# One-hot rows in four comparisons, and loads, stores and constant rows at other places of steps 0 to 2

## The chip, the cores and the metric

One Trainium2 chip, one core. The metric is the device time of one execution in microseconds (us), taken by the hardware; lower is better.

## What is computed

A layer on x of 16 sequences x 256 tokens x 128 features: a layer normalisation, causal attention with 16 heads of 8 and a position bias, and a mixture of 8 experts that gates the attention's output. Cut to what matters:

```
xn = layernorm(x)
s  = attention(xn)                        # LoRA projections, bias, causal softmax, output projection
expert = argmax(xn @ Wr + br)             # one expert for each of the 4096 tokens
for i in range(8):
    h   = relu((xn * (expert == i)) @ W1[i] + b1[i])
    out = out + h @ W2[i] + b2[i]         # a token of another expert adds relu(b1[i]) @ W2[i] + b2[i]
x + s * silu(out)
```

What the seven other experts add to a token is a row that depends on its expert alone. The kernel computes these constant rows once.

## The kernel before

It is written by hand, queue by queue: TensorE (PE), VectorE (DVE), ScalarE (ACT), GpSimd (POOL) and SyncE (SP, which only issues DMAs) each run an instruction list in order and meet at semaphores. Attention goes in 16 steps, one for each batch `i`. A step has six groups `g` = 0 to 5, (i, g), with eleven units of scores in all: two in each group, one in the last. For each unit PE computes the scores of batch i and, for batch i + 2, the same scores in another order; DVE takes the row maxima of the latter (`unit_max`, L784) and ACT the exponentials of the former (L729). In between PE projects the queries and keys of batch i + 4 (`project`, g = 1), turns the maxima of batch i + 1 (g = 2), projects its values (g = 3), and multiplies probabilities with values in bursts (L1293). The queries and keys are cut into bf16 parts that SP writes into a stack in SBUF (`store_both`, `store_q`, `store_k`); batch i + 3 is stored during step i, each store after a wait for its part, and PE waits for a batch's stores before its first use (`stack_ready`).

In steps 0 to 2 the routing is worked in between: logits, argmax, counts, and each token's place in a list sorted by expert. `tile_onehot` (L941) builds one-hot tile numbers on DVE, `tile_numbers` (L520) multiplies them on POOL with token numbers, and `row_onehot(c)` (L945 to L950) builds on DVE, for eight token tiles at a time, the one-hot of the row inside a tile. `slot_tokens` (L1203) multiplies both on PE in (2, 3) and so inverts the list; the row numbers that come out start the gathers (`fetch_rows`) on POOL. From (3, 2) on, 39 tiles of 128 tokens go through their experts on PE between the units of attention (`hidden` L1328, `output` L1336) until step 13.

The expert weights are loaded by eight DMAs of 512 KB (`load_expert`), the normalised rows are kept in device memory by four stores of 512 KB (`keep_rows`), from which the gathers read; all are issued by SP, and stand in its list at the places in `EXPERT_AT` and `KEEP_ROWS_AT`. `constant_rows` (L1350, L1352, at `CROW_AT`) needs all eight loads; `spread_rows` (L1359, at `CROW_SPREAD_AT`) copies its result to the eight experts, through two banks that ACT empties. Both write banks of the four that DVE's work shares in a fixed rotation (`bank_uses`): a use waits until the use four places before it has been read. The warm-up matmuls (L1128) do no work.

SP waits in order too: at (i, 0) it clears rows of a batch's stack once ACT has read the last unit of the step before (L400), at (i, 3) it loads the maxima of batch i + 1 (L411) once ACT has copied them.

Of the kernel before, what the change touches and what calls it, by code (L numbers as in the profile page):

```python
# [28 lines left out]
ALU = mybir.AluOpType  # L29
# [3 lines left out]
P = 128  # L33
# [48 lines left out]
NG = len(GROUPS)  # L82
# [19 lines left out]
TURN_AT = {PLACES[4 * q - 2]: q for q in range(2, QUADS)} | {ROWS_PLACE: 0, divmod(TURNS[4] - 1, NG): 1}  # L102
FETCH_AT = {divmod(ROWS_TURN - 4 + t, NG): (t,) for t in range(12)}
FETCH_AT |= {divmod(TURNS[4 * (t // 4) - 2] - (7, 6, 4, 3)[t % 4], NG): (t,) for t in range(12, SLOT_TILES)}
EXPERT_AT = {(0, g): g for g in range(NG)} | {(1, 1): 6, (1, 2): 7}
KEEP_ROWS_AT = {(0, 1): 0, (0, 2): 1, (0, 4): 2, (1, 2): 3}
K_ON_ACT = 2
CROW_AT = (1, 4)
CROW_SPREAD_AT = (1, 5)
FIRST_WEIGHTS_AT = (3, 0)  # L110


# [29 lines left out]
def bank_uses():  # L142
# [18 lines left out]
    for i in range(NB):  # L161
        for g, units in enumerate(GROUPS):
# [18 lines left out]
            if (i, g) == IDS_AT:  # L181
                vec.append(("ids",))
            if (i, g) == CROW_AT:
                vec.append(("crow",))
            if (i, g) == CROW_SPREAD_AT:
                vec += [("crow", 0), ("crow", 1)]
# [14 lines left out]
def program(nc, x, w_dense, lora, br, b1, w_experts, const_f32, const_bf16, const_rows, zero_rows, out):  # L201
# [14 lines left out]
    with ctx:  # L216
        def sb(name, shape, dt=F32):
            return ctx.enter_context(nc.sbuf_tensor(name, shape, dt))

        def sem(name):  # L220
            return ctx.enter_context(nc.semaphore(name))
# [24 lines left out]
        iota_row = cb[:, 2 * BLK + 2 * P + 2 * (NT + 1) * E + 2:]  # L246
# [33 lines left out]
        r32 = sb("r32", [P, 6, NT])  # L280
# [35 lines left out]
        row_hot = w_flat[:, 0:NT * P // 2].bitcast(BF16).rearrange("p (n m) -> p n m", m=P)  # L316
# [16 lines left out]
        S = {n: sem(n) for n in names}  # L333
# [36 lines left out]
        def store_k(eng, b, part):  # L370

            eng.wait_ge(S[f"part{part + 1}_done"], b + 1)
            for c in PLACES_K[part]:
                eng.dma_start(k_all[c::ROW_STEP, b % STACKS], parts[:, b % PART_BUFS, part, 1]).then_inc(S[f"q{part + 1}_out{b % PART_BUFS}"], 16)
# [10 lines left out]
        def _(sp):  # L385
# [27 lines left out]
            def keep_rows(c):  # L413

                if c == 0:
                    sp.wait_ge(S["xn_vec"], len(NORM_VEC))
                    sp.wait_ge(S["xn_act"], len(NORM_ACT))
                sp.wait_ge(S["xn_pool"], len([n for n in NORM_POOL if n < 8 * (c + 1)]))
                sp.dma_start(xn_tiles[:, 8 * c:8 * (c + 1), :], xn_all[:, 8 * c:8 * (c + 1), :]).then_inc(S["rows_kept"], 16)
# [15 lines left out]
            def load_expert(e):  # L435
                sp.dma_start(w_all[:, e, 0:NB1], w_experts[e]).then_inc(S["experts_in"], 16)
# [15 lines left out]
            for i in range(NB):  # L452
                for g in range(NG):
# [13 lines left out]
                    if i > 0 and g == TURN_MAX + 2 and i + 3 < NB:  # L467
                        store_q(sp, i + 3, 2)
                        store_k(sp, i + 3, 2)
                    if (i, g) in EXPERT_AT:  # L470
                        load_expert(EXPERT_AT[i, g])
                    if (i, g) in KEEP_ROWS_AT:
                        keep_rows(KEEP_ROWS_AT[i, g])
                    if (i, g) in LOAD_AT:
# [124 lines left out]
        def _(act):  # L599
# [52 lines left out]
            def counts():  # L652
                bank, emptied = wait_act_full(act, "counts")
                act.activation(tile_counts[:, :, :], bank[:, 0:2].unsqueeze(2).to_broadcast([P, 2, P]), ACT.Copy).then_inc(emptied, 1)
# [58 lines left out]
            def keep_crow():  # L713
                bank, emptied = wait_vec_full(act, "crow")
                act.activation(crow_sb[:, :], bank[:, 0:D], ACT.Copy).then_inc(emptied, 1)

            def spread_crow(h):
                bank, emptied = wait_vec_full(act, "crow", h)
                act.activation(w_all[:, 4 * h:4 * h + 4, CROW:WB], bank[:, :].rearrange("p (e d) -> p e d", d=D), ACT.Copy).then_inc(emptied, 1)

            for i in range(NB):
                for g, units in enumerate(GROUPS):
# [24 lines left out]
                    if (i, g) == COUNT_AT:  # L747
                        counts()
                    if (i, g) == CROW_AT:
                        keep_crow()  # L750
                    if (i, g) == CROW_SPREAD_AT:
                        spread_crow(0)
# [11 lines left out]
        def _(dve):  # L764
# [9 lines left out]
            def moments(c, n0, n1):  # L774

                dve.wait_ge(S[f"x_in{c}"], 16)
                for n in range(n0, n1):
                    last = dve.bn_stats(stats[:, n, :], x_all[:, n, :])
                return last
# [57 lines left out]
            for n in range(2):  # L837
                last = dve.scalar_tensor_tensor(w_eff[:, n, :], pv_bank[:, n * P:(n + 1) * P], LORA_SCALE, w_raw[:, n, :], ALU.mult, ALU.add)
# [106 lines left out]
            def row_onehot(c):  # L945

                dve.wait_ge(S["later_in"], 16)
                for n in range(8 * c, 8 * (c + 1)):
                    last = dve.tensor_scalar(row_hot[:, n, :], iota_row, r32[:, 5, n:n + 1], None, ALU.is_equal)  # L949
                last.then_inc(S["row_hot_done"], 1)  # L950

            def keep_ids():

# [17 lines left out]
            for b in range(2):  # L971
                for u in range(NU):
                    if b == 0 or not STATISTICS_FIRST <= u < STATISTICS_FIRST + 3:
                        unit_max(b, u)
                    for n in MOMENTS_FIRST.get((b, u), ()):
                        last = moments(1 + n // 8, n, n + 1)
# [65 lines left out]
            for i in range(NB):  # L1042
                for g, units in enumerate(GROUPS):
# [27 lines left out]
                    if (i, g) in ROW_HOT_AT:  # L1071
                        row_onehot(ROW_HOT_AT[i, g])
# [15 lines left out]
                    if (i, g) in GATED_AT:  # L1088
                        c = GATED_AT[i, g]
# [18 lines left out]
        def _(pe):  # L1108
# [86 lines left out]
            def slot_tokens():  # L1195


                pe.wait_ge(S["tile_hot_done"], 1)
                bank, full = begin_vec("ids")
                for n in range(NT):  # L1200
                    if n % 8 == 0:
                        pe.wait_ge(S["row_hot_done"], n // 8 + 1)
                    last = pe.matmul(bank[:, 0:2 * SLOT_ROWS], row_hot[:, n, :], tile_hot[:, n].rearrange("p c h -> p (c h)"),  # L1203
                                     start=(n == 0), stop=(n == NT - 1))
                last.then_inc(full, 1)
# [134 lines left out]
            def constant_rows():  # L1340


                pe.wait_ge(S["experts_in"], 16 * E)
                pe.wait_ge(S["b1_cols_done"], NC_H)
                pe.wait_ge(S["b1_pad"], 1)
                bank, full = begin_vec("crow")
                for e in range(E):
                    for c in range(NC_H):
                        chunk = NC_H * e + c
                        pe.matmul(bank[32 * c:32 * c + 32, 0:D], b1_flat[:, E * chunk:E * chunk + 32], w_all[:, e, W2 + c * D:W2 + (c + 1) * D],  # L1350
                                  start=(e == 0), stop=(e == E - 1 and c > 0), skip_group_check=True)
                pe.matmul(bank[0:32, 0:D], ones_f[0:E, 0:32], b2_sb, start=False, stop=True, skip_group_check=True).then_inc(full, 1)  # L1352

            def spread_rows(h):

                wait_vec_emptied(pe, "crow")
                bank, full = begin_vec("crow", h)
                for e in range(4):
                    last = pe.matmul(bank[:, e * D:(e + 1) * D], own_row[:, 4 * h + e:4 * h + e + 1].to_broadcast([P, P]), crow_sb[:, :],  # L1359
                                     start=(e == 0), stop=True, skip_group_check=True)  # L1360
                last.then_inc(full, 1)
# [32 lines left out]
            for i in range(NB):  # L1394
                for g, units in enumerate(GROUPS):
# [22 lines left out]
                    if (i, g) == IDS_AT:  # L1418
                        slot_tokens()
                    if (i, g) == CROW_AT:  # L1420
                        constant_rows()
                    if (i, g) == CROW_SPREAD_AT:
                        spread_rows(0)
# [97 lines left out]
```

## Time and profile before

| | us |
|---|---|
| median of 3 runs | 303.68 (302.49 to 304.88) |
| the profiled execution | 303.73 |
| its span, first to last instruction | 301.9 |

Busy shares of the span: PE 92%, DVE 74%, ACT 64%, POOL 44%. Steps 0 to 2 run from about 39.7 to 87 us, the tiles of the experts from about 97 to 268 us.

A line of a timeline gives start and duration of an instruction, or of a run of neighbours of one line (xcount), and in brackets how long its engine stood idle before it and whose end it waited for. PE's starts and ends overlap: matmuls are pipelined. `w_slots` is the memory that the one-hots share with the experts' weights.

### The profile page before, as it was taken

Reading aid. Unit: us, or ns where it says so; the run is one execution under the profiler, and the core shown is the slowest. Engines: PE = TensorE matmul, PEld = TensorE weight load, DVE = VectorE, ACT = ScalarE, POOL = GpSimd, SP = SyncE. Lnnn points to the kernel's source line nnn. Section 1 sums busy time; section 2 is a strip of 40 time slices with the busy share of each in tenths; the row PEclk is TensorE's granted clock in tenths of the full one; section 3 lists DMA queues with packets and bytes.
Section 4 is the critical chain, followed back from the end, with each engine's and each line's share of the span. In section 5 each row is a group of like instructions: output and inputs, shape, how many; then the busy total and the mean of one; then the engine's idle time right before and its main releaser. Section 6 shows DMA issues by size and latency. Waiting matters only on the chain.

```text
span 301.9 us, 12904 instructions
## 1 busy us (share of the span) xinstructions
PE 277.6 (92%) x5234; PEld 212.1 (70%) x5234; DVE 224.5 (74%) x512; ACT 192.8 (64%) x347; POOL 133.9 (44%) x210
## 2 busy tenths in 40 slices
PE   8999999799679979899999999999999999979972
PEld 3557558667456868788788888888788788867641
DVE  4787997889987565585775858676586867685996
ACT  3334254465548757768787877768687686638970
POOL 4173291115146366555656656555565433251000
PEclk9999999989999999999999999999999999999997
DMA  4899469671124141231414223142423314106533
GB/s 133 213 245 204 113 214 358 199 233 51 50 57 123 47 111 50 75 82 52 126 55 118 63 67 99 51 116 60 119 50 83 72 41 109 43 28 191 172 99 112
DMA packets 46810, 33.87 MB, mean 112 GB/s; under 512 B 5048, under 2 KB 44216, under 8 KB 46624
## 3 DMA queue, kind: packets, MB, share of 16 engines
q1 hardware_dynamic: 42520, 26.80, 32.0%
q0 software_dynamic: 2496, 5.12, 6.2%
q10 hardware_dynamic: 1736, 1.14, 1.6%
q8 instruction: 42, 0.69, 1.0%
q14 instruction: 16, 0.13, 0.2%
HBM read 13.17 MB, written 6.75 MB: 66 GB/s over the span
## 4 chain that ended last, share of the span: by engine, by line
PE 72%; DVE 18%; issue 5%; DMA 2%; SPq 1%; ACT 1%; POOL 1%; ACTq 0%; DVEq 0%; POOLq 0%
PE bank L1328 14%; PE bank L1336 12%; PE bank L1293 12%; PE bank L1241 11%; PE bank L1154 4%; DVE row_max L784 4%; PE bank L1249 3%; PE bank L1312 3%; PE bank L1221 3%; PE bank L1161 2%; DVE w_slots L949 2%; PE bank L1170 2%; PE bank L1320 2%; DVE xn_all L1035 2%; DVE xn_all L1029 1%
## 5 line engine op out<-in xcount | busy, mean ns | idle before, releaser
L784 DVE TENSOR_REDUCE row_max<-bank 128x2 f32<-128x512 f32 (+3 forms) x176 | 106.2, 626 | 30.8 <-PE bank L1229 28.3
L729 ACT ACTIVATE probs<-bank 128x512 f32<-128x512 f32 (+1 forms) x176 | 90.2, 558 | 51.1 <-PE bank L1249 48.6
L1241 PE MATMUL bank<-qk_stack 64*64 64x64 bf16 (+3 forms) x1024 | 61.0, 235 | 6.2 <-ACT probs L729 2.9
L1221 PE MATMUL bank<-qk_stack 64*64 64x64 bf16 (+3 forms) x1024 | 61.7, 236 | 0.8 <-DMA qk_stack<-parts 0.5
L528 POOL DMA_INDIRECT expert_rows<-y_slot,token_of x39 | 38.6, 989 | 41.4 <-PE bank L1328 27.5
L514 POOL DMA_INDIRECT xs_slot<-normalised_rows,from_row x39 | 39.0, 999 | 40.0 <-PE bank L1249 34.4
L1293 PE MATMUL bank<-probs,v_diag 128*32 128x64 f32 (+3 forms) x1024 | 48.3, 308 | 1.9 <-issue 1.2
L1241 PEld LDWEIGHTS bank<-qk_stack 64*64 64x64 bf16 x1024 | 34.0, 106 | 22.4 <-issue 8.6
L1328 PE MATMUL bank<-xsT_slot,w_slots 128*128 128x128 f32 x312 | 45.2, 285 | 3.2 <-issue 3.2
L711 ACT ACTIVATE w_slots<-w_all 128x1156 f32 x39 | 45.5, 1167 | 3.7 <-issue 2.9
L1017 DVE TENSOR_TENSOR hT<-bank,w_slots 128x512 f32<-128x512 f32 x39 | 26.9, 689 | 24.1 <-PE bank L1328 21.5
L1249 PE MATMUL bank<-cb 64*64 64x128 bf16 (+2 forms) x352 | 43.3, 241 | 0.0
L1229 PE MATMUL bank<-cb 64*64 64x128 bf16 (+2 forms) x352 | 43.2, 241 | 0.0
L1328 PEld LDWEIGHTS bank<-xsT_slot,w_slots 128*128 128x128 f32 x312 | 38.2, 191 | 6.2 <-issue 4.4
L1336 PE MATMUL bank<-w_slots,hT 128*128 128x128 f32 x312 | 41.3, 275 | 0.2 <-issue 0.2
L1336 PEld LDWEIGHTS bank<-w_slots,hT 128*128 128x128 f32 x312 | 38.0, 192 | 0.4 <-issue 0.3
L1221 PEld LDWEIGHTS bank<-qk_stack 64*64 64x64 bf16 x1024 | 33.6, 106 | 5.9 <-issue 4.7
L1293 PEld LDWEIGHTS bank<-probs,v_diag 128*32 128x32 f32 x1024 | 26.0, 110 | 14.2 <-issue 4.0
L501 POOL TENSOR_TENSOR parts<-rem,parts 128x512 bf16<-128x512 f32 x15 | 17.5, 1164 | 20.9 <-ACT parts L629 20.7
L1128 PE MATMUL bank<-zeros 128*128 128x512 bf16 x60 | 18.8, 421 | 2.3 <-DVE rem L828 1.2
L1249 PEld LDWEIGHTS bank<-cb 64*64 64x64 bf16 x352 | 19.8, 107 | 0.1
L1229 PEld LDWEIGHTS bank<-cb 64*64 64x64 bf16 x352 | 19.6, 107 | 0.0
(130 smaller groups left out, 343.8 us busy)
## 6 DMA issues: line engine op xcount, KB each, us to landing
qk_stack<-parts SPq DMA_DIRECT2D x120, 64.0 KB
qk_stack<-parts SPq DMA_DIRECT2D x32, 128.0 KB
w_all<-w_experts SPq DMA_DIRECT2D x8, 512.0 KB, 5.8
normalised_rows<-xn_all SPq DMA_DIRECT2D x4, 512.0 KB, 6.7
xn_all<-expert_rows SPq DMA_DIRECT2D x8, 256.0 KB, 4.7
out<-xn_all SPq DMA_DIRECT2D x7, 256.0 KB, 2.3
x_all<-x SPq DMA_DIRECT2D x3, 512.0 KB, 6.0
xs_slot<-normalised_rows,from_row POOLq DMA_INDIRECT x39
```

The costliest lines, as they stand in the source:

```text
L514: pool.indirect_dma_start(xs_slot[:, q % 2, t % 4, :], None, xn_dram[:, :], bass.IndirectOffsetOnAxis(from_row[:, t:t + 1], axis=0)).then_ ...
L528: pool.indirect_dma_start(y_dram[:, :], bass.IndirectOffsetOnAxis(token_of[:, t:t + 1], axis=0), y_slot[:, t % 3, :], None).then_inc(S[f"y ...
L711: act.activation(w_slot[t % 3], w_all[:, bass.ds(e, 1), :].rearrange("p o f -> p (o f)"), ACT.Copy).then_inc(S["w_done"], 1)
L729: act.activation(probs[:, m % PROBS, 0:w], bank[:, 0:w], ACT.Exp).then_inc(emptied, 1)
L784: dve.tensor_reduce(row_max[b % 2][:, n, pairs[0]:pairs[-1] + 1], bank[:, 0:ln_u * len(pairs)].rearrange("p (c k) -> p c k", k=ln_u), AX.X ...
L1221: pe.matmul(bank[to, c * ln_u:(c + 1) * ln_u], q[rows, p, n * BLK:(n + 1) * BLK], k[rows, p, 0:(n + 1) * BLK], start=(c == 0), stop=False, ...
L1229: last = pe.matmul(bank[to, 0:ln_u * len(pairs)].rearrange("p (c k) -> p c k", k=ln_u)[:, :, n * BLK:], ident_b[rows, rows], mask_qk[rows] ...
L1241: pe.matmul(bank[rows, c * ln_u:(c + 1) * ln_u], k[rows, p, kb * BLK:(kb + 1) * BLK], q[rows, p, kb * BLK:], start=(c == 0), stop=False, s ...
L1249: last = pe.matmul(bank[rows, 0:ln_u * len(pairs)].rearrange("p (c k) -> p c k", k=ln_u)[:, :, 0:BLK], ident_b[rows, rows], mask_kq[rows]. ...
L1293: last = pe.matmul(pv_bank[32 * j:32 * j + 32, half * T + kb * BLK:(half + 1) * T], v_diag[b % 2][:, kb, p, :], probs[:, (b * NU + w) % PR ...
L1328: last = pe.matmul(bank[:, c * P:(c + 1) * P], w_slot[t % 3][:, c * P:(c + 1) * P], xsT_slot[:, t // 4 % 2, t % 4, :], start=(c == 0), sto ...
L1336: last = pe.matmul(bank[:, 0:D], hT[:, t % 2, c, :], w_slot[t % 3][:, W2 + c * D:W2 + (c + 1) * D], start=(c == 0), stop=(c == NC_H - 1))
```

## The change

The 32 comparisons of `row_onehot`, each of one tile's row numbers against 0 to 127, become four, each over eight tiles with both operands broadcast. The expert loads, which stood one in each group of step 0 and two in step 1, go to every other group or so of steps 0 and 1, the last at (1, 5); the four stores of rows go to (0, 2), (0, 4), (1, 2) and (2, 0). The constant rows move from (1, 4) to (2, 1) and their spreading from (1, 5) to (2, 2); with them the rotation of the banks changes there.

```diff
-EXPERT_AT = {(0, g): g for g in range(NG)} | {(1, 1): 6, (1, 2): 7}
-KEEP_ROWS_AT = {(0, 1): 0, (0, 2): 1, (0, 4): 2, (1, 2): 3}
+EXPERT_AT = {(0, 1): 0, (0, 3): 1, (0, 5): 2, (1, 0): 3, (1, 1): 4, (1, 3): 5, (1, 4): 6, (1, 5): 7}
+KEEP_ROWS_AT = {(0, 2): 0, (0, 4): 1, (1, 2): 2, (2, 0): 3}
 K_ON_ACT = 2
-CROW_AT = (1, 4)
-CROW_SPREAD_AT = (1, 5)
+CROW_AT = (2, 1)
+CROW_SPREAD_AT = (2, 2)
...
             def row_onehot(c):
 
                 dve.wait_ge(S["later_in"], 16)
-                for n in range(8 * c, 8 * (c + 1)):
-                    last = dve.tensor_scalar(row_hot[:, n, :], iota_row, r32[:, 5, n:n + 1], None, ALU.is_equal)
-                last.then_inc(S["row_hot_done"], 1)
+                hot = [P, 8, P]
+                dve.tensor_tensor(row_hot[:, 8 * c:8 * (c + 1), :], iota_row.unsqueeze(1).to_broadcast(hot),
+                                  r32[:, 5, 8 * c:8 * (c + 1)].unsqueeze(2).to_broadcast(hot), ALU.is_equal).then_inc(S["row_hot_done"], 1)
```

## Rows read from the trace of the kernel before

**Rows 1.** The page, part 4: shares of the span in the chain that ended last.
```profile
PE 72%; DVE 18%; issue 5%; DMA 2%; SPq 1%; ACT 1%; POOL 1%; ACTq 0%; DVEq 0%; POOLq 0%
```

**Rows 2.** Timeline of DVE, 66 to 84 us (start, duration, line, operation, tiles, count).
```profile
67.96 1.48 DVE L941 TENSOR_TENSOR w_slots<-cf,r 128x1280 bf16<-128x1280 f32 x1
...
70.65 3.01 DVE L949 TENSOR_SCALAR w_slots<-cb,r 128x128 bf16<-128x128 bf16 x8
...
74.77 1.38 DVE L949 TENSOR_SCALAR w_slots<-cb,r 128x128 bf16<-128x128 bf16 x8
...
77.53 0.62 DVE L784 TENSOR_REDUCE row_max<-bank 128x2 f32<-128x512 f32 x1
...
79.70 0.68 DVE L828 TENSOR_TENSOR rem<-bank,parts 128x512 f32<-128x512 f32 x1
...
81.57 1.97 DVE L949 TENSOR_SCALAR w_slots<-cb,r 128x128 bf16<-128x128 bf16 x8
```

**Rows 3.** Timeline of PE, 67 to 84 us.
```profile
67.08 1.95 PE L1350 MATMUL bank<-w_all,b_cols 128*32 128x128 f32 x64
68.97 0.40 PE L1352 MATMUL bank<-hT,cf 8*32 8x128 f32 x2
...
69.89 2.05 PE L1359 MATMUL bank<-crow_sb,cf 128*128 128x128 f32 x16
...
75.37 0.27 PE L1241 MATMUL bank<-qk_stack 64*64 64x192 bf16 x2
...
77.41 0.27 PE L1241 MATMUL bank<-qk_stack 64*64 64x192 bf16 x2 [1.62 <-DVE row_max L784]
...
78.86 0.27 PE L1241 MATMUL bank<-qk_stack 64*64 64x192 bf16 x2
...
80.44 0.60 PE L1128 MATMUL bank<-zeros 128*128 128x512 bf16 x2 [1.17 <-DVE rem L828]
...
81.99 1.03 PE L1203 MATMUL bank<-w_slots 128*128 128x80 bf16 x24
83.60 0.46 PE L1203 MATMUL bank<-w_slots 128*128 128x80 bf16 x8 [0.58 <-DVE w_slots L949]
```

**Rows 4.** Timeline of POOL, 20 to 98 us.
```profile
37.32 6.94 POOL L504 TENSOR_SCALAR xn_all<-x_all,rstd,nmr 128x128 f32<-128x128 f32 x16 [5.88 <-DVE nmr L817]
...
70.11 2.34 POOL L520 TENSOR_TENSOR w_slots<-w_slots,cf 128x1280 bf16<-128x1280 bf16 x1 [6.88 <-DVE w_slots L943]
...
81.20 1.16 POOL L501 TENSOR_TENSOR parts<-rem,parts 128x512 bf16<-128x512 f32 x1 [6.93 <-ACT parts L629]
```

**Rows 5.** Line 949 alone, 70 to 73 us (duration in ns: min/median/max).
```profile
L949 DVE TENSOR_SCALAR w_slots<-cb,r x5: 243/245/1851, 70.6 to 72.9; 128x128 bf16<-128x128 bf16 x5
```

**Rows 6.** Groups by line and shape, DVE (count, busy us, mean ns, idle before).
```profile
L901 DVE TENSOR_TENSOR onehot_b<-cf,r 128x256 bf16<-128x256 f32 x1 | 0.4, 425 | 0.0
...
L862 DVE SCALAR_TENSOR_TENSOR nmax_rem<-row_max,nmax 128x32 f32<-128x32 f32 x2 | 0.4, 194 | 0.1
```

**Rows 7.** Timeline of SP's DMA issues, 36 to 100 us.
```profile
62.79 0.63 SPq L411 DMA_DIRECT2D qk_stack<-nmaxT  x1
...
70.68 0.64 SPq L400 DMA_DIRECT2D qk_stack<-zero_rows  x1
```

**Rows 8.** The tensor w_experts: its issues (ns, min/median/max) and landings (us).
```profile
L436 SPq DMA_DIRECT2D w_all<-w_experts x8: 432/814/1378, 39.2 to 59.9; - x8
...
DMA to landing us min/median/max: 3.9/5.8/8.4
```

**Rows 9.** Windows: length, busy us of PE, PEld, DVE, ACT, POOL; clock; DMA, GB/s.
```profile
57.40:59.50 2.10, 0.55 (x14) 0.34 (x14) 2.03 (x6) 1.45 (x3) 0.00 (x0) 1.00 0.54 141
59.50:63.00 3.50, 3.41 (x41) 1.82 (x41) 3.02 (x8) 1.52 (x4) 0.92 (x1) 0.51 0.75 243
63.20:88.70 25.50, 21.44 (x570) 15.61 (x563) 24.92 (x76) 13.75 (x29) 7.13 (x10) 1.00 0.27 75
75.80:77.40 1.60, 0.00 (x0) 0.00 (x0) 1.60 (x6) 0.65 (x2) 0.00 (x0) 1.00 0.47 127
```

## What the change was expected to do

> **What bounds the kernel now.** I read the page first, then the chain of waits over the first 125 us, then the timelines of the five queues between 36 and 98 us, since every edit lies in steps 0 to 2 (about 39.7 to 87 us). The page's chain goes through TensorE (PE) for 72% and through VectorE (DVE) for 18% [rows 1]. The DVE share matters here: from 63.2 to 88.7 us DVE is busy nearly throughout [rows 9], while PE stands still three times in step 2, for 1.62, 1.17 and 0.58 us, and each time the name behind the arrow is a DVE instruction; the last of them is the comparison of L949 itself [rows 3]. So in the end of step 1 and in step 2 DVE sets the pace. After step 3 has begun the tiles of the experts fill PE, and a microsecond lost or won at 87 us should come out at the end.
>
> The loads are not on that path. DMA has 2% of the chain [rows 1], and PE's idle time in steps 0 to 2 ends on DVE or ScalarE, never on a transfer. Spreading them can therefore give nothing directly; it can only make something late.
>
> **Part 1, the comparisons.** Thirty-two go, four come. What the old ones cost: an undisturbed group of eight takes 1.38 us; the groups at 70.65 and 81.57 take 3.01 and 1.97 [rows 2]. The excess of the first is one instruction of 1851 ns where most take 245 [rows 5]. It begins while GpSimd's (POOL's) product over the tile one-hot, L520, runs from 70.11 to 72.45, and it ends with it; the group at 81.57 likewise meets a POOL subtraction that ends at 82.36 [rows 4].
>
> No row shows the new instruction: 1024 elements, one bf16 and one float operand, both from SBUF and broadcast. Nearest are the same comparison of 256 elements, 425 ns [rows 6], and of 1280, 1.48 us [rows 2]; the line between them gives 1.2 us. The bounds are those two rows, 0.43 and 1.48. Taking 1.2, the two undisturbed groups (74.77, and the next) save 0.17 us each.
>
> For the first group the question is whether the broadcast form too is held up by POOL. It arrives at 70.65 with L520 running until 72.45. The nearest row, the same line at the same place against the same POOL instruction, was held to the end. A row against it: a two-operand DVE instruction, L862, took 194 ns [rows 6] in the middle of POOL's sixteen normalisations [rows 4], as if free; but those are 128 elements each, and L520 has 1280. I take the hold: start 72.45, end 73.65, against 73.66 now (70.65 + 3.01). The largest piece of the saving is then gone. The same for the last group, whose 0.6 us of waiting would stay.
>
> The Trainium skill, page "SBUF — State Buffer", section "Who interferes with whom", speaks against the change here: a VectorE instruction with two SBUF inputs contends with a GpSimd instruction that reads SBUF, and the second to be issued blocks until the first is done. By that rule the first group ends at 73.65 as above; without it at 71.85. No row of this trace shows it for a broadcast comparison.
>
> **Part 2, the constant rows.** In step 1 they take PE from 67.08 to 69.37 (2.29 us) and from 69.89 for 2.05 us [rows 3], 4.3 us together. There they cost little: DVE is busy with the one-hots. Taken out, PE reaches the eleventh unit of step 1 and then step 2 earlier and stops, because the projection in (2,1) needs the bank of the first maximum of batch 4, which DVE reads only after the first comparisons. From 67.1 to 74.3 PE has five units and one burst of 0.8 us left. (A unit alone, that of 78.86, takes 0.41 us with the tail of its last matmul: the next starts at 80.44 after 1.17 idle [rows 3]. Between neighbours I take 0.3.) That is 2.3 us of work in 7.2.
>
> In step 2 the same 4.3 us meet about 3.4 us of idle. Walk along PE in (2,1) to (2,3), under the hold. The projection ends at 75.37, as now [rows 3]. Constant rows: 77.66. Unit 4, 0.3: 77.96. Unit 5 needs DVE's maximum at 77.53, which ends 0.17 earlier than now, 77.98 [rows 2]; from unit 5 to the end of the turned maxima 78.86 - 77.41 = 1.45 [rows 3]: 79.43. The spread needs the bank that the remainder at 79.70 empties; that ends at 80.38 - 0.34 = 80.04 [rows 2]. Spread 2.05: 82.09. Unit 6, 0.3; warm-up, unit 7 and values, 81.99 - 80.44 = 1.55; the 32 matmuls of the slot numbers, 1.03 + 0.46 [rows 3]: 85.43. Now they end at 83.60 + 0.46 = 84.06. That is 1.37 later; the tails of the matmuls that I added overlap a little, so 1.3. DVE's last comparison, at about 83.2, is no longer what they wait for: the bound has moved from DVE to PE. What follows waits for these numbers (row ids, gathers, tile numbers) or is PE's own work, so 1.3 us go to the end.
>
> **The clock.** From 57.4 to 59.5 us PE was busy for 0.55 of 2.1 us; from 59.5 to 63.0 the granted clock was 0.51, the lower level of 1.2 GHz. An idle stretch of 1.6 us at 75.8 left it at 1.00 [rows 9]. The 4.9 us of idle between 67.1 and 74.3 are more like the first, so I expect a fall. Its price lies between nothing (over before the projection) and half of 3.5 us, 1.75; I take the middle, 0.9.
>
> **Part 3, the queue of SP.** Three loads of 512 KB now stand behind the maxima's load of 62.79 [rows 7], the first ahead of two 64 KB stores of batch 4. A load takes SP 0.81 us (0.43 to 1.38) and lands after 5.8 us (3.9 to 8.4) [rows 8]. The last of them is issued at about 66.5 and lands at 72.3, at worst at 74.9; the constant rows ask at 75.4. The stores of batch 4, behind one load, land before about 72.7 by the worst row; under the hold DVE doesn't ask for step 2 before 73.6. The last store of rows moves to step 2, behind the clearing now at 70.68 [rows 7] and five stores. With unit 10 of step 1 done 2 us earlier on ScalarE, that clearing starts near 68.4, the store at 72.6, and even at the worst load's 8.4 us it lands at 81, before the first gather, which has to wait for the slot numbers. All this is priced at nothing: the cover is that PE and DVE are late themselves. Without it each microsecond of lateness is one on PE. What these moves relieve, the stretch up to 55 us, has no DMA wait to lose.
>
> **The sum.** The profiled execution took 303.73 us (span 301.9 and 1.8 around it), against a median of 303.68. 303.73 + 0.0 (comparisons held) + 1.3 (PE in step 2) + 0.9 (clock) = 305.9.
>
> **The rivals.**
> Held, but no fall of the clock: 305.0. For it: the idle at 75.8 without a fall. Against: nearly 5 us of idle now. Chance 0.18.
>
> Not held by POOL. The first group ends at 71.85, so PE's walk starts 1.8 us earlier: projection 73.57, constant rows 75.86, unit 4 76.16, unit 5 to 77.65, remainder 78.24, spread 80.3, slot numbers 83.6, 0.4 before now: 303.3. At 0.43 us per comparison it is 302.5. PE's idle gap shrinks to about 1.5 us, so no fall. For it: L862 [rows 6]. Chance 0.23.
>
> Late loads. If the last expert load lands more than 8.9 us after its issue, past 75.4, the constant rows wait, and with them everything behind them on PE; 2 us over gives 307.9. For it: three loads in a row. Against: no load took more than 8.4 [rows 8]. Chance 0.08.
>
> The other way, all the idle of step 2 goes (3.4 us), because the constant rows fit wholly under waits that remain: 300.3. Against: the walk, in which PE is the later of the two. Chance 0.05.
>
> **How the numbers follow.** Forecast 305.9, chance 0.46; its own range is 305.0 to 306.8. The range 302.7 to 307.0 takes in the unheld case but for its end, and leaves out most of the late loads. About 1% (3 us) is what a measurement of this kernel can tell from no change. Faster by over 1% is the last rival and a little more, 0.06. Slower by over 1% (beyond 306.7) is the late loads and the upper end of the clock's price, 0.13. The rest, 0.81, is the same.
>
> **What would show it.** Right: a first L949 instruction of some 3 us that begins near 70.65 and ends with L520 plus 1.2; PE idle for about 3 us before the projection of batch 6; PE without a gap from it to the slot numbers; these ending near 85.4 or, with a clock of 0.5 in the rows around 75, later; the expert loads in nobody's wait. Wrong: a first comparison of 1.2 us (unheld); a wait of the constant rows on DMA (late loads); or an end of the slot numbers that moves by other than the whole time does, which would mean that the tiles' stage is not bound by PE alone.

## The result, and the profile after

The changed kernel takes 306.36 us (median of 30), the kernel before 304.93 (median of 30): a ratio of 1.0054, 95% interval 1.0032 to 1.0075, or 1.0 to 2.3 us more. The ratios leave out executions in a slower state that some of them show, so they differ a little from the quotient of the medians. The kernel is slower by less than 1%, as forecast in sign and size: 303.73 to 305.9 was 1.0071. The profiled execution took 304.75 us with a span of 302.9; it is one of the quicker ones, 1.6 us below the median.

The chain that ended last (page, part 4, shares of the span) answers to [rows 1]:

```profile
PE 78%; DVE 13%; issue 4%; ACT 1%; SPq 1%; DMA 1%; POOL 1%; DVEq 0%; POOLq 0%; ACTq 0%
```

DVE went from 18% to 13% and PE from 72% to 78%. The chain itself, in order of time (start, duration, what), shows where the stretch in question changed hands. Before, it leaves DVE only at the end of the last comparison:

```profile
81.64 1.91 DVE w_slots L949 x8
...
83.60 0.46 PE bank L1203 x8
```

After, it leaves DVE ten microseconds sooner, behind the maximum at 73.00, and stays on PE to the slot numbers:

```profile
73.00 0.61 DVE row_max L784
73.61 0.04 issue
73.65 1.13 PE bank L1154 x4
74.78 3.47 PE bank L1350 x64
```

The timeline of DVE answers to [rows 2]:

```profile
70.02 2.98 DVE L949 TENSOR_TENSOR w_slots<-cb,r 128x1024 bf16<-128x1024 bf16 x1
...
74.12 1.21 DVE L949 TENSOR_TENSOR w_slots<-cb,r 128x1024 bf16<-128x1024 bf16 x1
...
77.58 1.21 DVE L949 TENSOR_TENSOR w_slots<-cb,r 128x1024 bf16<-128x1024 bf16 x1
...
80.59 1.19 DVE L949 TENSOR_TENSOR w_slots<-cb,r 128x1024 bf16<-128x1024 bf16 x1
```

and that of POOL to [rows 4]:

```profile
69.58 2.34 POOL L520 TENSOR_TENSOR w_slots<-w_slots,cf 128x1280 bf16<-128x1280 bf16 x1 [6.66 <-DVE w_slots L943]
71.89 1.26 POOL L547 TENSOR_SCALAR nmax<-row_max 128x32 bf16<-128x32 f32 x1
...
80.59 2.21 POOL L501 TENSOR_TENSOR parts<-rem,parts 128x512 bf16<-128x512 f32 x1 [5.12 <-ACT parts L629]
```

Three free comparisons take 1.2 us each. The first takes 2.98 and ends at 73.00, 1.08 after L520. Read the two views together: at 71.89 POOL's L547, which takes 0.3 us elsewhere, takes 1.26, because now DVE is ahead; and at 80.59 both start together, DVE is free and POOL's subtraction takes 2.21 instead of 1.16 [rows 4]. In each of these meetings one of the two waits until the other is done.

The timeline of PE answers to [rows 3]:

```profile
67.61 0.30 PE L1241 MATMUL bank<-qk_stack 64*64 64x256 bf16 x2 [0.40 <-DMA qk_stack<-parts]
...
71.93 0.24 PE L1249 MATMUL bank<-cb 64*64 64x128 bf16 x2 [1.36 <-issue]
...
73.65 1.13 PE L1154 MATMUL bank<-xnT_all,w_eff 128*128 128x256 f32 x4 [1.47 <-DVE row_max L784]
74.71 3.54 PE L1350 MATMUL bank<-w_all,b_cols 128*32 128x128 f32 x64
78.18 0.44 PE L1352 MATMUL bank<-hT,cf 8*32 8x128 f32 x2
...
80.22 2.05 PE L1359 MATMUL bank<-crow_sb,cf 128*128 128x128 f32 x16
...
84.04 1.32 PE L1203 MATMUL bank<-w_slots 128*128 128x80 bf16 x32
```

and two windows (columns as in [rows 9]):

```profile
67.10:73.70 6.60, 2.76 (x85) 1.92 (x81) 6.56 (x7) 2.88 (x5) 3.95 (x4) 1.00 0.61 193
74.90:78.20 3.30, 3.30 (x65) 2.92 (x57) 3.30 (x7) 0.52 (x1) 0.57 (x1) 0.50 0.45 116
```

PE stands still for 3.8 of the 6.6 us before the projection, in four pauses of which none is longer than 1.47 us. (For one of them, 1.36 us, the profile shows no releaser; the projection had to wait for DVE's maximum at 72.92 through that time in any case.) Then the clock is at 0.50, 1.2 GHz, and the 64 matmuls of the constant rows take 3.54 us where they took 1.95. From 73.65 to the end of the slot numbers PE has no gap, and all 32 matmuls of L1203 run in one piece: they no longer wait for a comparison.

### The profile page after: what moved, and what is told of

The parts are those of the page before. It is cut to its first block, busy times and chain, and to the rows that moved or that the text cites. A ratio compares the mean times of both kernels' runs of the same rounds, so it can differ in the third digit from the quotient of the medians.

```text
span 302.9 us, 12876 instructions
## 1 busy us (share of the span) xinstructions
PE 279.3 (92%) x5234; PEld 214.4 (71%) x5234; DVE 224.4 (74%) x484; ACT 193.3 (64%) x347; POOL 136.2 (45%) x210
## 3 DMA queue, kind: packets, MB, share of 16 engines
q10 hardware_dynamic: 1736, 1.14, 1.6%
## 4 chain that ended last, share of the span: by engine, by line
PE 78%; DVE 13%; issue 4%; ACT 1%; SPq 1%; DMA 1%; POOL 1%; DVEq 0%; POOLq 0%; ACTq 0%
PE bank L1328 14%; PE bank L1293 12%; PE bank L1241 12%; PE bank L1336 12%; PE bank L1154 5%; PE bank L1249 4%; DVE row_max L784 3%; PE bank L1128 3%; PE bank L1312 3%; PE bank L1161 3%; PE bank L1221 2%; PE bank L1170 2%; PE bank L1320 2%; PE bank L1147 1%; PE bank L1350 1%
## 5 line engine op out<-in xcount | busy, mean ns | idle before, releaser
L1328 PE MATMUL bank<-xsT_slot,w_slots 128*128 128x128 f32 x312 | 45.5, 286 | 2.6 <-issue 2.6
L1328 PEld LDWEIGHTS bank<-xsT_slot,w_slots 128*128 128x128 f32 x312 | 38.3, 191 | 4.9 <-issue 2.8
L501 POOL TENSOR_TENSOR parts<-rem,parts 128x512 bf16<-128x512 f32 x15 | 18.5, 1235 | 19.1 <-ACT parts L629 18.9
L1249 PEld LDWEIGHTS bank<-cb 64*64 64x64 bf16 x352 | 20.1, 108 | 1.5 <-issue 1.5
L1154 PE MATMUL bank<-xnT_all,w_eff 128*128 128x256 f32 x64 | 17.8, 403 | 1.8 <-DVE row_max L784 1.5
```

The costliest lines, as they stand in the source:

```text
L1249: last = pe.matmul(bank[rows, 0:ln_u * len(pairs)].rearrange("p (c k) -> p c k", k=ln_u)[:, :, 0:BLK], ident_b[rows, rows], mask_kq[rows]. ...
L1328: last = pe.matmul(bank[:, c * P:(c + 1) * P], w_slot[t % 3][:, c * P:(c + 1) * P], xsT_slot[:, t // 4 % 2, t % 4, :], start=(c == 0), sto ...
```

## The experiments

Executions of one kernel spread by several us, so beside each ratio, which is to the kernel before measured along with that run, stands a stretch of the profiled execution: from the start of L933 on DVE, one of the last steps of the routing, the same in all kernels, to the end of the slot numbers (L1203) on PE. Each stretch is that of one execution; the two profiles of the changed kernel differ by 1.02 us.

| kernel | L933 starts | L1203 ends | stretch | against before | ratio to before (95%) |
|---|---|---|---|---|---|
| before | 66.12 | 84.06 | 17.94 | | |
| changed | 65.58 | 85.36 | 19.78 | +1.84 | 1.0054 (1.0032 to 1.0075) |
| changed, again | 66.98 | 87.78 | 20.80 | +2.86 | 1.0104 (1.0065 to 1.0143) |
| comparisons alone | 66.02 | 83.41 | 17.39 | -0.55 | 0.9977 (0.9946 to 1.0008) |
| constant rows alone | 65.97 | 87.07 | 21.10 | +3.16 | 1.0059 (1.0021 to 1.0097) |
| loads and stores alone | 65.87 | 89.51 | 23.64 | +5.70 | 1.0209 (1.0166 to 1.0251) |
| changed, swapped | 65.84 | 83.73 | 17.89 | -0.05 | 0.9980 (0.9957 to 1.0004) |
| changed, warm-up | 65.87 | 84.95 | 19.08 | +1.14 | 1.0004 (0.9969 to 1.0039) |
| changed, POOL twice | 66.07 | 86.99 | 20.92 | +2.98 | 1.0060 (1.0026 to 1.0095) |
| comparisons alone, swapped | 66.10 | 82.48 | 16.38 | -1.56 | 0.9951 (0.9920 to 0.9983) |

**The comparisons alone.** The kernel before, with only this edit (shortened):

```diff
-                for n in range(8 * c, 8 * (c + 1)):
-                    last = dve.tensor_scalar(row_hot[:, n, :], iota_row, r32[:, 5, n:n + 1], None, ALU.is_equal)
+                dve.tensor_tensor(row_hot[:, 8 * c:8 * (c + 1), :], ...)     # as in the change
```

> Only the comparisons are changed; loads, stores and constant rows stay as before. Theory (the first broadcast comparison is held by POOL's product L520, and the other engine is held where DVE comes first): the first L949 takes about 2.9 us and ends with L520 plus 1.1; the second and third save 0.17 us each against the old groups; the last, if it starts no later than POOL's L501, takes 1.2 us and saves 0.6. DVE still sets the pace, so the slot numbers end 0.4 to 0.9 us earlier than in the kernel before, and the time falls by 0.4 to 0.9 us (ratio 0.997 to 0.999). Rival A (no hold): first L949 1.2 us, time down by 2.5 us (ratio 0.992). Rival B (the comparisons cause the loss of the changed kernel): time up by 1 us or more (ratio 1.004).

Timelines of DVE and then of POOL:

```profile
70.55 2.89 DVE L949 TENSOR_TENSOR w_slots<-cb,r 128x1024 bf16<-128x1024 bf16 x1
...
81.03 1.87 DVE L949 TENSOR_TENSOR w_slots<-cb,r 128x1024 bf16<-128x1024 bf16 x1
```

```profile
70.02 2.34 POOL L520 TENSOR_TENSOR w_slots<-w_slots,cf 128x1280 bf16<-128x1280 bf16 x1 [6.89 <-DVE w_slots L943]
...
80.65 1.16 POOL L501 TENSOR_TENSOR parts<-rem,parts 128x512 bf16<-128x512 f32 x1 [4.73 <-ACT parts L629]
```

The stretch is 0.55 us shorter, as the hold wants it; the rival without a hold wanted 2.5. The time, 0.9977, can't be told from 1 by its interval, but it excludes both rivals. Here POOL was first at 80.65, and DVE's last comparison waits: 1.87 instead of 1.2, ending at 82.90, 1.1 after POOL. In the second profile of the changed kernel the same two instructions met the other way round: DVE came first, at 82.40, and POOL's subtraction, begun at 83.01, took 1.62 us instead of 1.16. So the order of arrival decides, not the kind of instruction.

**The constant rows alone.** 

```diff
-CROW_AT = (1, 4)
-CROW_SPREAD_AT = (1, 5)
+CROW_AT = (2, 1)
+CROW_SPREAD_AT = (2, 2)
```

> Only the constant rows are moved, to (2, 1) and (2, 2); 32 comparisons, loads and stores as before. Theory (PE has too little idle time in step 2 and loses the higher clock in the idle stretch that opens ahead of it): PE idle for 2 to 3 us before the projection of batch 6, a granted clock of about 0.5 somewhere between 73 and 79 us, PE without a gap to the slot numbers, these 1.3 to 2.6 us later than in the kernel before; time up by as much (ratio 1.004 to 1.009). Rival A (it is the clock's fall that costs, the place alone nothing): up by 0.9 and only where the clock is low. Rival B (the loads' new places cause the loss): no change (ratio 1.000).

Timeline of PE:

```profile
74.15 2.08 PE L1154 MATMUL bank<-xnT_all,w_eff 128*128 128x256 f32 x4 [3.15 <-DVE row_max L784]
76.16 3.64 PE L1350 MATMUL bank<-w_all,b_cols 128*32 128x128 f32 x64
```

This one edit brings a loss as large as that of the changed kernel's first measurement, 1.0059 against 1.0054. PE is idle for 3.15 us, the projection takes 2.08 us instead of 1.13 and the constant rows 3.64 instead of 1.95; from 74.1 to 80.3 the granted clock is 0.51. The new comparisons and loads are not needed for it. This run doesn't separate the place from the clock (rival A); the warm-up below does.

**The loads and stores alone.** 

```diff
-EXPERT_AT = {(0, g): g for g in range(NG)} | {(1, 1): 6, (1, 2): 7}
-KEEP_ROWS_AT = {(0, 1): 0, (0, 2): 1, (0, 4): 2, (1, 2): 3}
+EXPERT_AT = {(0, 1): 0, (0, 3): 1, (0, 5): 2, (1, 0): 3, (1, 1): 4, (1, 3): 5, (1, 4): 6, (1, 5): 7}
+KEEP_ROWS_AT = {(0, 2): 0, (0, 4): 1, (1, 2): 2, (2, 0): 3}
```

> Only the places of the loads and of the stores of rows are changed; the constant rows stay at (1, 4) and therefore ask for all eight loads at about 67 us. Theory (the new places by themselves win nothing, because no engine waits for a DMA up to 55 us, and the last load lands near 70 us): PE waits for w_experts 3 us before L1350, the first comparison starts about 3 us later but was held until 72.4 anyway, so the time rises by about 2 us (ratio 1.005 to 1.008). Rival (spreading relieves the DMA rings and that helps): PE waits as much, but steps 0 and 1 are shorter by 1 us or more ahead of 67 us, and the time rises by less than 1 us or falls.

Timeline of PE:

```profile
71.69 3.64 PE L1350 MATMUL bank<-w_all,b_cols 128*32 128x128 f32 x64 [4.78 <-DMA w_all<-w_experts]
```

and of DVE:

```profile
76.64 0.69 DVE L784 TENSOR_REDUCE row_max<-bank 128x8 f32<-128x512 f32 x1 [6.85 <-PE bank L1229]
```

The direction was right, the size wrong by a factor of three: 6.3 us (1.0209 of 303.36) against 2. Three things were missed. The wait is 4.78 us, not 3. The clock falls in it, so L1350 takes 3.64. And the last unit of step 1 stands behind the constant rows on PE, so DVE, which waits for that unit's maximum, starts its first comparison at 77.25, long after the hold. Steps 0 and 1 are no shorter ahead of it: L933 starts at 65.87 against 66.12. That is the rival's refutation, and it explains why the change moves the constant rows at all: with these loads they can't start before 71.7. In the changed kernel they start at 74.71, so about 3 us of lateness were still covered.

**The changed kernel, swapped.** The first row comparison stands ahead of the tile one-hot on DVE:

```diff
-ROW_HOT_AT = {(1, 5): 0, ...}
+ROW_HOT_AT = {(1, 4): 0, ...}
...
-                    if (i, g) == TILE_HOT_AT:
-                        tile_onehot()
                     if (i, g) in ROW_HOT_AT:
                         row_onehot(ROW_HOT_AT[i, g])
+                    if (i, g) == TILE_HOT_AT:
+                        tile_onehot()
```

> The changed kernel, but the first row comparison stands ahead of the tile one-hot (L941) in DVE's order, so that POOL's L520 starts after it and then runs beside maxima that read PSUM. Theory (the hold of the first comparison costs 1.8 us, and with it the idle stretch that lowers the clock): first L949 1.2 us; the second starts at once or is held for 0.5 us; the projection of batch 6 starts 1.5 to 1.9 us earlier than in the changed kernel, the slot numbers end 1.1 us earlier, or 2 us if the clock stays up; ratio to the kernel before 0.997 to 1.002. Rival (PE is bound in step 2 by the constant rows alone, whatever DVE does): slot numbers as in the changed kernel, ratio 1.005.

Timelines of DVE, then of PE:

```profile
67.69 1.22 DVE L949 TENSOR_TENSOR w_slots<-cb,r 128x1024 bf16<-128x1024 bf16 x1
...
72.61 1.78 DVE L949 TENSOR_TENSOR w_slots<-cb,r 128x1024 bf16<-128x1024 bf16 x1
```

```profile
72.15 1.13 PE L1154 MATMUL bank<-xnT_all,w_eff 128*128 128x256 f32 x4
73.21 1.95 PE L1350 MATMUL bank<-w_all,b_cols 128*32 128x128 f32 x64
...
78.61 2.02 PE L1359 MATMUL bank<-crow_sb,cf 128*128 128x128 f32 x16 [0.63 <-DVE rem L828]
...
82.41 1.32 PE L1203 MATMUL bank<-w_slots 128*128 128x80 bf16 x32
```

The first comparison is free (1.22), the second held for 0.57. The projection starts 1.5 us earlier than in the changed kernel and at the full clock, and the stretch falls by 1.89 us, to that of the kernel before. The loss is gone without moving the constant rows back. The rival is refuted in its numbers, but not wholly in its thought: the new places still have a price. The 32 matmuls of L1203 run in one piece here too, behind the spread rows, and the last run below, with the same swap and the old places, ends the slot numbers 1.51 us sooner on the common stretch (16.38). What the swap takes away is the hold of the first comparison and the clock's fall.

**The clock.** Twelve warm-up matmuls in that idle stretch, and, on the same chip, the changed kernel once more:

```diff
-WARM_SCORES = {(1, 9): 1, (2, 7): 2}
+WARM_SCORES = {(1, 9): 1, (2, 3): 12, (2, 7): 2}
```

> The changed kernel with twelve warm-up matmuls (0.22 us each) ahead of the fourth unit of step 2, in the idle stretch of PE before the projection of batch 6. Theory (the lower clock in the constant rows costs 0.9 us): the granted clock stays at 1.00 through 79 us, L1350 takes 1.9 instead of 3.5 us, the slot numbers end 0.9 us earlier than in the changed kernel; ratio to the kernel before 1.000 to 1.004. Rival (the constant rows wait for DVE's remainder of batch 6 either way, so the clock costs nothing): L1350 1.9 us, slot numbers end as in the changed kernel, ratio 1.005.

> The changed kernel once more, for a comparison with the next ones on the same chip. Ratio 1.003 to 1.008, slot numbers near 85.4 us. Both theories expect the same here.

Timeline of PE with the warm-up:

```profile
70.44 2.76 PE L1128 MATMUL bank<-zeros 128*128 128x512 bf16 x12 [0.55 <-DVE row_max L784]
...
73.94 1.13 PE L1154 MATMUL bank<-xnT_all,w_eff 128*128 128x256 f32 x4 [0.34 <-DVE row_max L784]
75.00 1.95 PE L1350 MATMUL bank<-w_all,b_cols 128*32 128x128 f32 x64
...
79.83 2.02 PE L1359 MATMUL bank<-crow_sb,cf 128*128 128x128 f32 x16 [0.64 <-DVE rem L828]
...
83.63 1.32 PE L1203 MATMUL bank<-w_slots 128*128 128x80 bf16 x32
```

and, of the changed kernel again:

```profile
75.06 2.08 PE L1154 MATMUL bank<-xnT_all,w_eff 128*128 128x256 f32 x4 [3.03 <-DVE row_max L784]
77.06 3.64 PE L1350 MATMUL bank<-w_all,b_cols 128*32 128x128 f32 x64
```

With the clock up the constant rows take 1.95 us, and PE then waits 0.64 us for the remainder, the wait of the prediction's walk. The stretch is 19.08: 0.70 less than in the first profile of the changed kernel and 1.72 less than in the second. So it is not the first part of the constant rows that costs where the clock stays up, but the spreading (2.02 us), which can't start before that remainder. The clock's price is not one number. In the first profile it fell after the projection had passed; in the second the projection too ran at the lower level. As a time the warm-up brings the kernel from 1.0104 to 1.0004, two intervals that don't overlap; that is more than the 0.7 to 1.7 us of the stretch explain, and the rest is not settled (the last section names a source of spread). Against the first measurement of the changed kernel, 1.0054, the intervals overlap.

**POOL's product twice.** In the changed kernel, a second product, into spare memory and ahead of the real one:

```diff
                 pool.wait_ge(S["tile_place_done"], 1)
+                pool.tensor_tensor(spare_hot, tile_hot[:, :, 1, :], tile_ids.unsqueeze(2).to_broadcast([P, NT, SLOT_ROWS]), ALU.mult)
                 pool.tensor_tensor(tile_hot[:, :, 1, :], ...)
```

> The changed kernel with POOL's product L520 done twice, once into spare memory. Theory (the first broadcast comparison is held for as long as POOL's products run): the first L949 lasts 2.3 us longer, about 5.3 us, and ends with the second product plus 1.1; if the hold passes at an instruction's boundary, it ends as before after the first product and the second product is held for 1.1 instead. In the first case everything behind moves by 2.3 us: ratio to the kernel before 1.011 to 1.016; in the second case ratio 1.004 to 1.008 and one product of 3.4 us. Rival (the long first comparison has nothing to do with POOL): L949 2.9 us, both products 2.3 us, ratio 1.005.

Timelines of DVE, then of POOL (the lines are one or two further down here):

```profile
70.50 2.98 DVE L951 TENSOR_TENSOR w_slots<-cb,r 128x1024 bf16<-128x1024 bf16 x1
74.61 2.16 DVE L951 TENSOR_TENSOR w_slots<-cb,r 128x1024 bf16<-128x1024 bf16 x1
```

```profile
70.06 2.34 POOL L521 TENSOR_TENSOR xsT_slot<-w_slots,cf 128x1280 bf16<-128x1280 bf16 x1 [6.90 <-DVE w_slots L945]
72.36 3.32 POOL L522 TENSOR_TENSOR w_slots<-w_slots,cf 128x1280 bf16<-128x1280 bf16 x1
```

The second case of the expectation: the hold passes at an instruction's end. The comparison is held by the first product, to 72.40; the second product is then held by the comparison (3.32 us instead of 2.34); and the next comparison, at 74.61, is held by that product until 75.68 (2.16 instead of 1.2). A long comparison that had nothing to do with POOL is excluded.

**The comparisons alone, swapped.** Loads, stores and constant rows as before, the four comparisons, and the swap:

> Loads, stores and constant rows as before; the four broadcast comparisons, the first of them ahead of the tile one-hot (L941) in DVE's order. Theory (DVE sets the pace there and the hold of the first comparison is 1.8 us of it): first L949 1.2 us, the second held for 0.5 us at most, the slot numbers end about 2 us earlier than in the kernel before, near 82 us; ratio 0.991 to 0.996. Rival (what DVE wins there is lost again in a later wait, of PE on the banks or of the gathers): slot numbers earlier by 2 us, but the ratio 0.997 to 1.000.

Timelines of DVE, then of PE:

```profile
67.95 1.22 DVE L949 TENSOR_TENSOR w_slots<-cb,r 128x1024 bf16<-128x1024 bf16 x1
...
73.61 1.23 DVE L949 TENSOR_TENSOR w_slots<-cb,r 128x1024 bf16<-128x1024 bf16 x1
```

```profile
82.02 0.46 PE L1203 MATMUL bank<-w_slots 128*128 128x80 bf16 x8 [0.48 <-DVE w_slots L949]
```

No comparison but the last is held, the slot numbers end 1.56 us earlier on the common stretch (about 2 were expected), and the time is 0.9951 of that before (0.992 to 0.9983): 301.96 against 303.17 us. This version is faster than both kernels. The rival's 0.997 to 1.000 is less likely but not shut out, since the interval reaches into it. DVE still sets its pace: PE waits 0.48 us for the last comparison.

## Why the prediction held, point by point

**Comparisons held, 0.0.** Right in the main thing. The first group starts at 70.02 and ends with L520 plus 1.08; 1.2 us per comparison was the measured 1.21. Alone, the edit wins 0.55 us on the stretch. The Trainium skill, page "SBUF — State Buffer", section "Who interferes with whom", has the rule for it: the second of the two to be issued waits for the whole of the first. The traces agree in both directions (2.98 us on DVE at 70.02, 2.21 us on POOL at 80.59). The prediction's row against the hold, L862, stays unexplained: in the kernel before it took 194 ns at 41.73, inside a POOL normalisation that began near 41.6 and took 478 ns.

**One step failed: the last group.** "The same for the last group, whose 0.6 us of waiting would stay" holds with comparisons alone (1.87 us, POOL first), but not in the changed kernel, where DVE arrived together with POOL and POOL waited (1.19 against 2.21 us). In the warm-up run POOL was first again, and the comparison took 1.86 us. So which of them waits there was a matter of a few tenths of a microsecond. It cost nothing, since that comparison no longer decides.

**PE in step 2, 1.3 us.** Right on the stretch: 1.14 where the clock stays up (warm-up), and 1.51 between the two swapped kernels (the loads' and stores' new places included). The time alone doesn't show it: with the warm-up it is 1.0004, and the upper end of the interval, 1.0039, is 1.2 us. The constant rows alone are enough for the loss, the bound moves from DVE to PE as the walk said, and L1203 runs in one piece.

**The clock, 0.9 us.** The fall came; from 74.9 the clock was at 0.50. PE's idle time before it was smaller than the walk had it, 3.8 of 6.6 us against 4.9 of 7.2. Its price was 0.70 us in one profile and 1.72 in another, inside the range of 0 to 1.75 that was given for it. The profile after and the walk both end at about 85.4, but that is partly chance: the walk's 85.4 was without the clock's price, and this execution was half a microsecond ahead at L933.

**Loads and stores, nothing.** Right, with the cover that was named. In the changed kernel the last load is issued at 64.9, and none took more than 7.1 us to land, so it was there by about 72.6 (with the loads alone PE was released at 71.69; 72.3 was predicted), and the constant rows ask at 74.7. The walk left out that PE asks for batch 4's stores long before DVE does: it waits 0.40 us for them at 67.61, and 1.11 in the swapped kernel. In the changed kernel this costs nothing, as DVE is busy for 6.56 of the 6.60 us around it and decides. How much the cover is worth was shown by taking it away, 6.3 us, and there my own expectation was too small: it left out that a wait on PE stops DVE too and lets the clock fall.

**The sign of being wrong that came.** The prediction named an end of the slot numbers that moves by other than the whole time. In the first profile of the changed kernel it moved by 1.30 us and the execution by 1.02; in the second by 3.72 and only 1.13. The way to the tiles is not where it went: from the end of L1203 to the first L1328 it is 12.1 to 12.7 us in all ten profiles. The tiles' stage itself was 2.1 us shorter in that execution (last section). So "1.3 us go to the end" holds for the stretch up to the tiles, and that the forecast time came out so near is in part luck.

**What remains open.** What makes L862 run free beside POOL. Also, whether the spread loads have any worth of their own behind the moved constant rows: 1.0054 and 1.0104 with them and 1.0059 without can't be told apart.

## What to carry to other kernels

Fewer instructions on a vector engine save little where the engine is held: look at what GpSimd runs at that moment, and reorder before rewriting. On the stretch the rewrite alone won 0.55 us; the swap won 1.0 us on top of that, and 1.9 us in the changed kernel, where the clock's fall went with it. Work moved from a stage where PE has slack into one where it seems idle has to be walked through bank by bank, since idle time that comes before the moved work is of no use to it; here it also lowered the clock at which the moved work then ran.

## What the runs showed of the hardware that was not expected

With two products of POOL back to back the hold alternated between DVE and POOL: DVE got its turn between them (72.40), and POOL its own after one comparison.

The time from the first to the last start of L1328, the stage of the experts' tiles whose program is the same in all kernels, was 167.2 us in the profile before, 167.1 in that after, 165.1 in the changed kernel again, 165.3 with comparisons alone and 167.9 with the warm-up. Two microseconds come and go there between executions, as much as the whole effect of this change, so one time of one execution can't judge it; the common stretch can. PE's idle time in it was 3.9 us in the profile before and 2.3 in that of the changed kernel again, which is 1.7 of the 2.1 us between them; nearly all of it stands without a releaser. The clock doesn't explain it, 1.00 in both. Why the pauses differ was not tried.
